# First attention of a fused attention and expert kernel: score rows in one round over four row groups instead of two halves

## What was changed

The score rows of a unit were issued in two halves of two row groups and two banks, the first after the first exponential of the unit before, the second after the second exponential. Now one wait for both exponentials stands ahead of one round over all four row groups, for query half 0 and then for query half 1. The number of matmuls and their operands are the same. The semaphore that releases the maxima still counts two halves: it is raised after the last matmul of group 1 and after that of group 3.

```diff
-                for k in range(2):
-                    if positive(n := u.n(2, k - 1)):
-                        pe.wait_ge(s_aexp, n)
-                        pe.nop(nofuse=True)
-                    for q in range(2):
-                        for g in (2 * k, 2 * k + 1):
-                            r = slice(32 * g, 32 * g + 32)
-                            last = mm(core[:, g, q * w:(q + 1) * w], qT[r, s, q * P:(q + 1) * P],
-                                      kT2[r, s, q * w:(q + 1) * w], start=True, stop=True)
-                    last.then_inc(s_ascore, 1)
+                if positive(n := u.n(2, 0)):
+                    pe.wait_ge(s_aexp, n)
+                    pe.nop(nofuse=True)
+                for q in range(2):
+                    for g in range(NG):
+                        r = slice(32 * g, 32 * g + 32)
+                        last = mm(core[:, g, q * w:(q + 1) * w], qT[r, s, q * P:(q + 1) * P],
+                                  kT2[r, s, q * w:(q + 1) * w], start=True, stop=True)
+                        if q == 1 and g % 2 == 1:
+                            last.then_inc(s_ascore, 1)
```

## The program it belongs to

```python
def _L0_xattn_ref(x, z, Wq, Wkv, Wo):
    NUM_HEADS, HEAD_DIM = 16, 8
    Q = (x @ Wq.T).reshape(B, xN, NUM_HEADS, HEAD_DIM)
    KV = (z @ Wkv.T).reshape(B, zN, 2, NUM_HEADS, HEAD_DIM)
    K = KV[:, :, 0]
    V = KV[:, :, 1]
    attn = jnp.einsum('bqhd,bkhd->bhqk', Q, K) * SCALE
    attn = jax.nn.softmax(attn, axis=-1)
    O = jnp.einsum('bhqk,bkhd->bqhd', attn, V).reshape(B, xN, DIM)
    return O @ Wo.T

x = x + _L0_xattn_ref(_layernorm(x, axis=-1), ctx_512, ...)
```

## The kernel as it stood

| | |
|---|---|
| median of 3 runs | 2291.8 us (2291.03 to 2296.93) |
| profiled execution, its own time | 2293.68 us |
| profiled execution, span | 2291.9 us |
| granted TensorE clock, mean | 0.961 |
| PE busy | 2095.8 us (91%) |
| DVE busy | 1676.6 us (73%) |
| ACT busy | 1664.2 us (73%) |
| POOL busy | 1499.3 us (65%) |
| L655 (score rows), x1024 | 20.6 to 513 us |

### Its profile

One profiled execution on the slowest core, in us unless ns is written; L12 is line 12 of the kernel. 1 busy time (PEld: TensorE's weight loads), 2 busy tenths in 40 slices (PEclk: granted clock), 3 DMA queues, 4 the chain that ended last, 5 costly groups with the idle time before them and its releaser, 6 DMA issues. The chain is left out here.

```text
span 2291.9 us, 89070 instructions
## 1 busy us (share of the span) xinstructions
PE 2095.8 (91%) x33384; PEld 1786.5 (78%) x33384; DVE 1676.6 (73%) x5851; ACT 1664.2 (73%) x3618; POOL 1499.3 (65%) x2461
## 2 busy tenths in 40 slices
PE   6998888884996999999999999999999999994869
PEld 4777677774995788888888888888888888873646
DVE  4877777773663678888888887888888888875633
ACT  4666566652773788888988898898889888975520
POOL 1565555553663567878888787888788878875640
PEclk9998999996997999999999999999999999997989
DMA  5231122102220001111110111011100000000357
GB/s 131 48 56 46 31 46 47 19 12 45 69 67 13 24 29 44 45 35 37 38 38 26 36 35 35 7 48 48 35 6 7 7 7 6 6 3 2 96 185 228
DMA packets 103702, 100.02 MB, mean 44 GB/s; under 512 B 39754, under 2 KB 77678, under 8 KB 103278
## 3 DMA queue, kind: packets, MB, share of 16 engines
q1 hardware_dynamic: 86638, 78.57, 12.5%
q0 software_dynamic: 16640, 15.76, 2.3%
HBM read 51.92 MB, written 56.80 MB: 47 GB/s over the span
## 5 line engine op out<-in xcount | busy, mean ns | idle before, releaser
L1841 DVE TENSOR_REDUCE rdx<-core 128x16 f32<-128x1920 f32 (+1 forms) x128 | 284.7, 2224 | 99.1 <-PE core L812 99.1
L1337 POOL DMA_INDIRECT xs_d<-xpay,dest x256 | 278.5, 1088 | 85.4 <-issue 80.1
L1157 ACT ACTIVATE kbd<-core 128x1024 f32<-128x1024 f32 (+1 forms) x256 | 248.1, 1021 | 24.3 <-PE core L852 18.1
L1237 POOL TENSOR_SCALAR st_h<-st_h 128x1 f32<-128x1 f32 x192 | 44.5, 232 | 237.2 <-DVE st_h L1550 172.4
L812 PEld LDWEIGHTS core<-pTm,qT 32*128 32x128 f32 x4096 | 125.9, 186 | 57.3 <-issue 47.5
L1183 ACT ACT_TABLE_LOAD x128 | 164.2, 1283 | 2.3
L1137 ACT ACT_TABLE_LOAD x124 | 159.1, 1283 | 2.2
L1504 DVE TENSOR_REDUCE rdx<-core 128x8 f32<-128x960 f32 x128 | 141.8, 1149 | 19.2 <-PE core L655 13.3
L798 PE MATMUL pair<-zT,wq 128*128 128x128 f32 x1024 | 149.7, 290 | 1.8 <-ACT zT L1124 1.8
L845 PE MATMUL core<-qT,pTm 32*128 32x128 f32 (+1 forms) x4096 | 150.3, 284 | 0.0
L812 PE MATMUL core<-pTm,qT 32*128 32x128 f32 (+1 forms) x4096 | 149.8, 283 | 0.4 <-ACT pTm L1162 0.4
(11 more groups left out here) (273 smaller groups left out, 6621.6 us busy)
## 6 DMA issues: line engine op xcount, KB each, us to landing
c_d<-big SPq DMA_DIRECT2D x64, 256.0 KB, 2.5
big<-c_d SPq DMA_DIRECT2D x32, 512.0 KB
qT<-xs_d SPq DMA_DIRECT2D x72, 64.0 KB
xs_d<-big SPq DMA_DIRECT2D x8, 520.0 KB, 2.8
yb<-y_d SPq DMA_DIRECT2D x64, 64.0 KB, 1.8
xs_d<-xpay,dest POOLq DMA_INDIRECT x256, 2.3
big<-in_w SPq DMA_DIRECT2D x8, 512.0 KB, 4.0
out<-big SPq DMA_DIRECT2D x32, 128.0 KB
```

The source lines that it names most:

```text
L1157: af(pTb[0:u.T, 2 * k:2 * k + 2, :], core[0:u.T, 2 * k:2 * k + 2, :], ACT.Exp, scale=SCALE).then_inc(s_pexp, 1)
L1337: g_.indirect_dma_start(out=xs1_d, out_offset=bass.IndirectOffsetOnAxis(ap=dest[:, v.bs, k:k + 1], axis=0), in_=xpay[:, v.bs, k, :], in_of ...
L1841: v_.tensor_reduce(nm_part[0], core[:, :, 0:4 * T].rearrange("p g (c t) -> p g c t", c=4), AX.X, ALU.max, negate=True).then_inc(s_part, 1)
```

## Timing with the edit

New time over old: 1.015, so slower.

The changed kernel took 2328.55 us (median, 2327.91 to 2330.02) against 2294.36 us for the kernel before over the same runs: a ratio of 1.015, with an interval of 1.0122 to 1.0178. The profiled execution took 2327.91 us at a span of 2326.2 us and a mean granted clock of 0.955; for the kernel before, the span was 2291.9 us and the clock 0.961. The slowdown of 34 us is about twice the 16 us that were forecast, and outside the range.

A forecast was written before the change was run, and what follows sets the result against it. The prediction took a VectorE and TensorE loop in the first attention as the bound, lengthened from 7.07 to 7.38 us a unit by the second exponential; 12 + 4 = 16 us slower gave 2307 us, range 2295 to 2320.

The forecast's parts named there:

- the 16 us that were forecast: First attention, all 64 units: predicted slowdown, 12 us from units at full pace plus 4 us from the others.
- the old loop: First attention before the change: column scores, values, denominators, normalising operations and maxima repeat every 7.07 us; row scores are off it.
- the new loop: First attention after the change: column scores, second exponential, rows, first half, maxima, next column scores; 7.38 us against 7.07.
- the rows would start 0.06 us after the second exponential: First attention: lag of 0.06 us from the second exponential's end to the score rows, a term of the 7.38 us.
- the first half would be ready after three quarters of the round, 0.95 us: Score rows: first half signals after 12 of 16 instructions, 0.95 us in, at 332.45, where VectorE was ready at 332.14.
- the 7.38 us of the forecast: First attention, predicted unit: 3.16 to the second exponential's end, 0.06 to rows, 0.95 to first half, 3.21 from maxima on.
- two row groups at a time need 1.88 us for the rows, and four about 1.1: Score rows on TensorE: 16 instructions take 1.88 us two groups at a time, about 1.1 us with four streaming together.
- 40 units lose 0.31 us, and 24 at the lower clock 0.15: First attention: some 40 of 64 units lose 0.31 us each, the others, at TensorE's lower clock, 0.15 us.
- The way to the other side: First attention: halved row-score time wins at low clock, less dense TensorE work leaves fewer such units; about 2280 us, faster 0.11.

## Afterwards

### Why the prediction was right in its direction and too small by half

The main cause: the score rows were made to wait for the second exponential, and with that its end, the rows and the maxima became one serial chain that closes the loop of every unit. At the full clock a unit went from 7.07 to 7.82 us. Three runs show it. The kernel before with nothing but the wait moved, its old order of matmuls kept, lost as much as the change (ratio 1.0167, 1.0119 to 1.0215; 7.82 us from unit to unit). The second exponential, cut from 1.02 to 0.59 us by leaving out the fourth row group, took 0.43 us off each unit of the changed kernel (7.82 to 7.39) and nothing off those of the kernel before (7.07 in both, ratio 0.9998). A smaller part of the loss came with the clock: 23 of the 63 steps had their column scores at the lower clock, where it had been 12. What makes the clock fall stays open.

Point by point:

- **That the old loop ran through column scores, values, denominators and maxima, with the second exponential off it: right.** The shortened exponential shows it.
- **That the new loop runs through the second exponential, the rows and the first maxima: right, at the full clock.** After the change VectorE stands idle for 0.66 us before the maxima, until the rows are done, where it had no wait there. In most units at the lower clock the loop is still the old one (15 of 23). What the split had bought is seen most plainly with the waits and halves of the kernel before kept and only the signal for the first maxima held back to the end of the second half: 7.71 us a unit and a ratio of 1.0197.
- **That the rows would start 0.06 us after the second exponential: wrong, it is 0.26 us** (337.04 to 337.30). The trace of the kernel before had the number: its first exponential ended at 330.52, and the rows started at 330.78. The forecast wrote down both times and used neither. Without the empty instruction behind the wait the lag is 0.14 us, so 0.12 us of it come with that instruction.
- **That the first half would be ready after three quarters of the round, 0.95 us: wrong, it is 1.18 us.** The term was worked out from a count of instructions as if they ended one by one, evenly. With both signals moved to the last matmul, the maxima start only 0.03 to 0.04 us later, so the signal of the first half comes practically when everything is done: the 16 instructions start in four steps of four, and the last four end within 0.05 us of each other. The two missed terms, 0.20 and 0.23 us, are all but 0.01 of the difference between the 7.38 us of the forecast and the 7.82 us measured.
- **That two row groups at a time need 1.88 us for the rows, and four about 1.1: the 1.1 was right (1.09), the reading of 1.88 was wrong.** Matmuls that are released together stream together, in either order: with one wait and the old order the same 16 instructions took 1.11 us. The 1.88 us were a half of 1.08 us, and a second such half that started 0.80 us later because it waited for its own exponential. When that exponential was cut by 0.43 us, the 1.88 fell to 1.46. Even in the kernel before, the whole took 1.11 us in units at the full clock where both exponentials had ended ahead of it. So the change had no faster round to offer. A merged row of the timeline hides a wait within it. The Trainium skill states in "TensorEngine Tiling (Array Packing)", under Key Properties, that different tiles of the array work independently and in parallel; the 1.11 us in the two-half order agree with it.
- **That 40 units lose 0.31 us, and 24 at the lower clock 0.15: wrong in both sizes and in the count.** In the kernel before only 12 of the 63 steps from unit to unit were at the lower clock; 15 more were longer than that pace at the full clock. At the lower clock nothing was lost (9.1 us before, 8.9 after), since there the values end so late that in 15 of the 23 steps the maxima hardly waited (under 0.1 us). But 11 more steps were at the lower clock. The last maxima start 36.8 us later. As an estimate from these counts, 51 steps at the full clock, longer by 0.61 us on average (7.47 to 8.08), make about 31 us, 11 steps that went on to the lower clock (8.08 to 8.88) about 9, and the 12 that were there before give back about 3. The forecast had no term for the second of these.
- **The way to the other side, shorter rows and fewer units at the low clock: it did not come.** TensorE was busy for 26 us less, and the granted clock over the first attention was 0.93, where it had been 0.95. It stood at 0.5 in 21 stretches, not 10. Nor does TensorE's busy time order the kernels: from 20 to 500 us it was busy for 416 us with the first signal held back and for 383 us in the changed kernel without the empty instruction, and the clock stood at 0.5 in 23 stretches in the first and 15 in the second. These are counts from one trace of each.

### What to carry to other kernels

When two consumers' halves are merged into one wait, the price is not only the later start: look for the reader at the other end whose first half could begin before the second was written, and put the whole chain (last release, lag, full round, signal) into one sum. Take lags and start-to-signal times from a place in the trace where the same wait already ends last, not from a count of instructions. And before an operation is called slow because of how it is packed, slice its row: a long merged row may be two short ones with a wait between.

### What the runs showed of the hardware that was not expected

Half of the score rows and all of them take the same time. Eight instructions on two row groups and 16 on four both need about 1.1 us at the full clock, and the maxima are released 1.18 us after the first matmul in either order. In the old order with one wait, four instructions were in flight within 0.1 us of the start and eight after 0.6 us, where the kernel before, with the same first eight instructions, had two and four. Matmuls that come later in the program can start ahead of earlier ones: in the kernel before with the shortened second exponential, the second half's first instructions start 0.15 us after that exponential, at 335.97, and four of the first half's eight start after them, from 336.07 on, at the times at which they would have come alone. That each row group works through its own matmuls without waiting for earlier ones of other groups is an inference from this; the records do not name the row group.

An empty instruction between a wait and the first matmul cost 0.12 us in a unit where that wait ended last: the lag from the exponential's end was 0.26 us with it and 0.14 us without. Where TensorE was still working through the first half, the second half's lag was 0.14 us with it.

A loop can change its members with the clock. At the full clock the changed kernel's maxima waited 0.66 us for the score rows; at the lower clock they waited less than 0.1 us in 15 of 23 units, and a unit took 8.9 us on average where it had taken 9.1.
